# First scores of a head in four column tiles, and the values' key tiles dealt anew to the four quadrants

### What does this kernel compute?

```python
q, k = rope(q), rope(k)                              # 32 heads, 16 dimensions
gate = einsum('bshd,bnhd->bhsn', q, kmean)           # 32 chunks of 64 keys
allowed = the 4 best chunks of each query, causal    # its own chunk among them
scores = einsum('bshd,bthd->bhst', q, k) * scale
scores = where(allowed, scores, NEG)
p = softmax(scores)
o = einsum('bhst,bthd->bshd', p, v)
o = o * rsqrt(mean(o * o) + eps) * o_norm_weight * sigmoid(g)
out = x + o @ Wo.T + experts(x)
```

### What does the change do?

The first group of scores of each head (`g == 0`) is computed as four matmuls of 32 keys each, one in each column tile, in place of one of 128 keys; the correction on the own chunk is split likewise. In TensorE's loop the second group of values moves from the next iteration to the end of its own, the third stays in the next between the first and the second piece, and `max_rows` moves ahead of the third piece. `QUAD` gives ten of the sixteen key tiles another column tile. On VectorE the maxima of a head are finished earlier: their two small operations go around the first pieces in another order, the first of them at the end of the iteration before.

```diff
-QUAD = {1: 0, 2: 1, 3: 2, 4: 3, 5: 0, 0: 1, 9: 2, 6: 1, 7: 2, 10: 3, 8: 3, 11: 3, 12: 2, 13: 0, 14: 0, 15: 1}
+QUAD = {1: 0, 2: 1, 3: 2, 4: 3, 5: 0, 0: 2, 9: 3, 6: 2, 7: 1, 10: 1, 8: 0, 11: 3, 12: 2, 13: 3, 14: 1, 15: 3}
...
-PV_LAST = {14, 15, 12, 11}
+PV_LAST = {[j for tiles in PV_ORDER for j in tiles if QUAD[j] == r][-1] for r in range(4)}
...
                 dst = s2_pair(i)
+                if g == 0:
+
+                    for j in PV_ORDER[0]:
+                        at, (q0, q1) = TILE_AT[j][1], q_range(j)
+                        for r in range(4):
+                            k0 = j * P + 32 * r
+                            mm = pe.matmul(dst[32 * r:32 * r + 32, at:at + q1 - q0], kstack[:, h % RING, k0:k0 + 32],
+                                           qstack[:, h, q0:q1], start=True, stop=(j > 1), tile_position=(0, 32 * r))
+                        if j == 1:
+                            for r in range(4):
+                                mm = pe.matmul(dst[32 * r:32 * r + 32, at + P:at + 2 * P], idb[:, 32 * r:32 * r + 32],
+                                               own_sb[:, 1, :], start=False, stop=True, tile_position=(0, 32 * r))
+                    mm.then_inc(s2_done, 1)
+                    return
...
                 if h + 2 < NH:
                     piece(h + 2, 0)
                 if h >= 1:
-                    values(h - 1, 1)
+                    values(h - 1, 2)
                 if h + 2 < NH:
                     piece(h + 2, 1)
-                if h >= 1:
-                    values(h - 1, 2)
                 if h < NH:
                     scores(h, 1)
                     scores(h, 2)
-                if h + 2 < NH:
-                    piece(h + 2, 2)
                 for what, i in uses:
                     if what == "max":
                         max_rows(i)
                 if h + 2 < NH:
-                    piece(h + 2, 3)
+                    piece(h + 2, 2)
...
                 if h < NH:
                     values(h, 0)
+                if h + 2 < NH:
+                    piece(h + 2, 3)
+                if h < NH:
+                    values(h, 1)
                 if h + 2 < NH:
                     piece(h + 2, 4)
...
             for n in range(1, NP_):
                 piece(1, n)
+            maxima_own(1)
...
                 if h + 2 < NH:
                     piece(h + 2, 0)
                 if h + 1 < NH:
-                    maxima_own(h + 1)
+                    maxima(h + 1)
                 if h + 2 < NH:
                     piece(h + 2, 1)
-                if h + 1 < NH:
-                    maxima(h + 1)
...
+                if h + 2 < NH:
+                    maxima_own(h + 2)
```

### Where does the old version spend its time?

The page is one execution under the profiler, slowest core; times in us unless marked ns, Lnnn a source line. Parts: engine busy times, 40 slices in busy tenths (PEclk is TensorE's granted clock), DMA queues, the critical chain, the costliest instruction groups (busy, mean ns, idle before and its releaser), DMA issues.

```text
span 323.2 us, 7966 instructions; the slowest of 8 cores (313.2 to 323.2 us)
## 1 busy us (share of the span) xinstructions
PE 304.5 (94%) x3162; PEld 210.3 (65%) x3162; DVE 228.2 (71%) x660; ACT 183.5 (57%) x266; POOL 102.5 (32%) x84
## 2 busy tenths in 40 slices
PE   6679989999999999988979999999999999999975
PEld 6256768888788878783346566666656565666644
DVE  2194894971989548981798687877788788877443
ACT  4032437054143266541267888888878788888860
POOL 0000678374569944255090010200021040511020
PEclk9779998988999889997999999999999999999999
DMA  7990292998705839999013322332233233231001
GB/s 161 293 311 24 84 304 69 237 248 224 201 1 159 207 91 162 270 211 297 16 55 95 97 67 85 100 100 80 71 99 98 58 95 100 62 88 52 4 0 65
DMA packets 22372, 40.75 MB, mean 126 GB/s; under 512 B 4176, under 2 KB 12112, under 8 KB 21600
## 3 DMA queue, kind: packets, MB, share of 16 engines
q1 hardware_dynamic: 22336, 40.25, 46.3%
HBM read 32.64 MB, written 7.60 MB: 124 GB/s over the span
## 4 chain that ended last, share of the span: by engine, by line
PE 77%; DMA 9%; DVE 5%; issue 3%; ACT 2%; POOL 1%; SPq 1%; DVEq 0%
PE ps L774 14%; PE ps L790 13%; PE ps L804 12%; PE ps L665 11%; PE ps L693 8%; DMA k_parts<-arena 4%; PE ps L899 3%; DMA arena<-wb 3%; DMA vall<-wqkv 3%; PE ps L618 2%; PE ps L651 2%; PE ps L677 2%; PE ps L748 2%; PE ps L757 2%; PE ps L965 2%
## 5 line engine op out<-in xcount | busy, mean ns | idle before, releaser
L1186 ACT ACTIVATE arena<-ps 128x1024 f32<-128x1024 f32 (+1 forms) x96 | 87.9, 917 | 10.2 <-PE ps L790 7.3
L1490 DVE TENSOR_REDUCE arena<-ps 128x1 f32<-128x512 f32 x96 | 62.8, 684 | 20.4 <-PE ps L774 20.4
L774 PE MATMUL ps<-kstack,qstack 127*32 127x512 bf16 x640 | 71.7, 388 | 0.1
L804 PE MATMUL ps<-arena,vall 128*17 128x256 f32 (+3 forms) x1024 | 64.4, 306 | 0.1
L1486 DVE CUSTOM_DVE_ANT_0 ps<-ps,tri_sb 128x512 f32<-128x512 f32 x64 | 44.5, 697 | 16.3 <-PE ps L774 16.3
L790 PE MATMUL ps<-qstack,kstack 128*128 128x256 bf16 (+3 forms) x512 | 51.6, 237 | 0.0
L790 PEld LDWEIGHTS ps<-qstack,kstack 128*128 128x128 bf16 x512 | 35.6, 97 | 17.6 <-issue 12.5
L804 PEld LDWEIGHTS ps<-arena,vall 128*17 128x17 f32 x1024 | 37.4, 96 | 9.5 <-ACT arena L1186 1.2
L774 PEld LDWEIGHTS ps<-kstack,qstack 127*32 127x32 bf16 x640 | 22.6, 93 | 27.2 <-DVE arena L1490 17.4
L472 POOL TENSOR_SCALAR maskq<-arena 128x256 bf16<-128x256 f32 x7 | 7.5, 1068 | 72.1 <-DVE arena L1458 71.9
L1328 DVE TENSOR_TENSOR xl<-qstack,xh 128x512 fp32r<-128x512 f32 x16 | 15.0, 985 | 20.3 <-ACT xh L1034 20.3
(11 more groups left out here) (172 smaller groups left out, 530.8 us busy)
## 6 DMA issues: line engine op xcount, KB each, us to landing
k_parts<-arena SPq DMA_DIRECT2D x16, 384.0 KB, 6.3
kstack<-k_parts SPq DMA_DIRECT2D x32, 192.0 KB, 3.2
qstack<-x SPq DMA_DIRECT2D x4, 1024.0 KB, 11.0
kstack<-k_parts SPq DMA_DIRECT2D x32, 128.0 KB, 3.0
qstack<-xt SPq DMA_DIRECT2D x3, 1024.0 KB, 15.5
arena<-rope SPq DMA_DIRECT2D x4, 512.0 KB, 13.3
kstack<-k_parts SPq DMA_DIRECT2D x32, 64.0 KB, 2.9
qstack<-xt SPq DMA_DIRECT2D x4, 256.0 KB, 4.7
```

The lines of the kernel that those rows point to most:

```text
L774: mm = pe.matmul(o, qstack[0:P - 1, h, q0:q0 + 32], kstack[0:P - 1, h % RING, key:key + BW], start=True, stop=True, tile_position=(0, at))
L804: mm = pe.matmul(PV[32 * r:32 * r + VW, q0:q1], v4[:, h, j, :], prob[:, i % PROBS, at:at + q1 - q0], start=(j in PV_FIRST), stop=(j in PV_ ...
L1186: nc.scalar.activation(prob[:, i % PROBS, 0:WIDTH[g]], s2_pair(i)[:, 0:WIDTH[g]], ACT.Exp, scale=float(HD) ** -0.5).then_inc(exp_done, 1)
L1490: nc.vector.tensor_reduce(mxp[:, h % 2, n:n + 1], S1[i % 2], AX.X, ALU.max).then_inc(s1_read, 1)
```

### What were the times without the change?

| | |
|---|---|
| median time (2 runs, 324.6 and 327.53) | 326.06 us |
| profiled execution, time | 325.02 us |
| profiled execution, span of its slowest core | 323.2 us |
| TensorE (PE) busy | 304.5 us, 94% |
| VectorE (DVE) busy | 228.2 us, 71% |
| ScalarE (ACT) busy | 183.5 us, 57% |
| GpSimd (POOL) busy | 102.5 us, 32% |
| granted TensorE clock, mean of the slowest core | 0.960 |

### What happened to the run time?

New time over old: 0.966, so faster.

The changed kernel takes 314.91 us (median of 11 runs, 311.55 to 319.05), the kernel before 325.30 us beside it (10 runs): a ratio of 0.966 with a 95% interval of 0.960 to 0.972, 10.4 us by the medians and some 11 us by the ratio.

What follows compares the result with a forecast made beforehand. The prediction took TensorE to set the pace of the loop over heads. Tiling's 9 us and the spread's 3 us made 12, less 2 for counter-effects gave 10 us, hence 316 us, range 309 to 324.

Steps and rivals of the forecast that it cites:

- TensorE alone sets the pace of the loop: Loop over heads: TensorE sets the pace, busy all 20.00 us from 200 to 220 us, ScalarE 16.94, VectorE 15.28.
- Tiling the first scores saves 0.19 + 0.10 us a head, 9 us in 32 heads: Around each head's first scores: both changes between tiled and whole array go, 0.29 us x 32 heads, or 9 us.
- The new spread saves 0.1 us a head, 3 us: Fullest column tile, values and maxima's rows: some 64 columns of four passes fewer, 0.1 us per head or 3 us.
- 832 columns as today's load of the fullest column tile: Fullest column tile after the change: carries values and maxima's rows of 832 columns' worth, some 64 less than before.
- The move of the second values fills the time between pieces: Second group's values, moved into their head, put work between fourth and fifth pieces, where VectorE has to read; no size given.
- ScalarE nearly full, 2 us off: ScalarE in the loop: two exponentials of 1.02 us and more per head, nearly full at 4.0 us; part of 2 us off.
- The way to the other side, TensorE waiting in each head for the second exponential: Second values behind their exponential: TensorE waits 0.35 us a head, 11 us, ending at 327 or 330; slower by over 2%: 0.06.
- 12 us less 2: Whole loop: gains of 9 us from tiling and 3 us from spread, less 2 us for counter-effects, giving 10 us.

### Why the time was forecast right, with two steps of the reasoning wrong

The forecast was 316 us, in a range of 309 to 324; the time was 314.91 us.

**The main cause: neither part does it alone.** The second group of values left the stretch between a head's first and second scores, and the first scores became tiled. By the heads' lengths in the traces the loop gained 10.8 us. Tiling alone brought 2.5 us of them (324.50 us in all, beside 326.77 for the kernel before). The new order and spread with whole first scores brought 5.2 us (320.55 us). That leaves 3.1 us that exist only when both are there. Taking the order away from the changed kernel cost 6.9 us, taking the tiling away 5.6, and taking the new spread away 1.6. Of the order's 6.9 us, 5.7 came with TensorE's new order of values and pieces, about as much as the tiling is worth. Its main move is that of the second values; the third values' move ahead of the second piece and the fourth piece's behind the first values belong to it and weren't measured apart.

**How the parts hang together.** In the kernel before, the first scores started 0.40 us after the fifth piece and were held from two sides for the same time. One is the change between tiled pieces and whole scores: with whole first scores in the new order the step is 0.41 us, though ScalarE's copy of the maxima's rows had ended 0.34 us before. The Trainium skill ("TensorEngine Tiling (Array Packing)", Tiling Modes, Key Properties) says that changing the tiling mode drains TensorE; by that rule the step belongs to the change of mode, and this trace agrees. The other is a chain through ScalarE: second scores, exponential 1.02 us, copy 0.58 us, and 0.11 us later the next head's first scores. With the tiling alone the step stays at 0.39 us. With that copy also split, so that the needed half ends earlier, it fell to 0.23 us. In the changed kernel these weights again load 0.11 us after the copy's end (208.45), but the step is already down to 0.22 to 0.23 us, so both ends come together there; whether a split copy would gain anything in it is not shown:

```profile
207.87 0.58 ACT L1173 COPY qstack<-ps 32x512 bf16<-32x512 bf16 x1
...
208.56 0.13 PEld L794 LDWEIGHTS ps<-qstack,kstack 128*32 128x32 bf16 x4
208.62 0.36 PE L794 MATMUL ps<-qstack,kstack 128*32 128x256 bf16 x4
```

**Why moving the second values helps.** A head is made of two stretches. The one from the second scores to the next first scores holds the chain through ScalarE; it takes 2.48 us in the kernel before (209.29 to 211.77) and 2.51 in the changed one (206.11 to 208.62), and didn't shrink. The other, what TensorE does between the first and the second scores, went from 1.91 us (207.38 to 209.29) to 1.48 (204.63 to 206.11). It took 1.83 us with the tiling alone, 1.81 with the new spread too, 1.57 with TensorE's new order of values and pieces added, and 1.48 with the maxima earlier as well. This is the next head's first scores in the kernel before:

```profile
211.77 0.27 PE L790 MATMUL ps<-qstack,kstack 128*128 128x256 bf16 x1
```

The second values went from this part into the time in which TensorE had been waiting for ScalarE and, ahead of the fifth piece, for VectorE. In heads in which VectorE also picks chunks, the last piece before the second scores waits for VectorE in the old order (0.23 us ahead of the weights at 242.62 below). In the old order a block of values followed that piece, and VectorE went without work meanwhile: with tiling and split copy, 0.89 us idle ahead of the reduction. In the changed kernel the block stands ahead of the piece, and the idle time is 0.37 us. This is read from the timelines; no run changes VectorE's picking alone. They show VectorE, and in the first that piece's weights, of the kernel with the split copy and of the changed kernel:

```profile
242.48 0.69 DVE L1505 CUSTOM_DVE_ANT_0 ps<-ps,tri_sb 128x512 f32<-128x512 f32 x1
242.62 0.10 PEld L775 LDWEIGHTS ps<-kstack,qstack 127*32 127x32 bf16 x4 [0.23 <-DVE arena L1509]
...
243.17 0.69 DVE L1505 CUSTOM_DVE_ANT_0 ps<-ps,tri_sb 128x512 f32<-128x512 f32 x1
...
244.83 0.69 DVE L1509 TENSOR_REDUCE arena<-ps 128x1 f32<-128x512 f32 x1 [0.89 <-PE ps L775]
```

```profile
239.99 0.69 DVE L1500 CUSTOM_DVE_ANT_0 ps<-ps,tri_sb 128x512 f32<-128x512 f32 x1
...
240.67 0.69 DVE L1500 CUSTOM_DVE_ANT_0 ps<-ps,tri_sb 128x512 f32<-128x512 f32 x1
...
241.79 0.69 DVE L1504 TENSOR_REDUCE arena<-ps 128x1 f32<-128x512 f32 x1 [0.37 <-PE ps L774]
```

Point by point:

- *TensorE alone sets the pace of the loop.* Wrong, and this is the step that failed first. It was busy all 20 of 20 us, but part of that was waiting that the matmul records cover. ScalarE's chain held a plain head as much as the change of mode did, and, by the timelines, VectorE's a head with picking.
- *Tiling the first scores saves 0.19 + 0.10 us a head, 9 us in 32 heads.* The sizes were nearly right for the changed kernel: 0.18 and 0.08 to 0.09 us a head. The step of multiplying them by 32 and giving them to the tiling alone was wrong: alone it saved 0.09 us a head and 2.5 us, and taken from the changed kernel 5.6 us.
- *The new spread saves 0.1 us a head, 3 us.* Right for a plain head: 0.11 us. It was 1.6 us over the loop, since heads with picking gained nothing. The forecast also gave 832 columns as today's load of the fullest column tile. That was the load before; it is 768 now (values of 640 and 128 for the maxima's rows).
- *The move of the second values fills the time between pieces.* It was given no price, and with the two moves that go with it in TensorE's order it was worth 5.7 us, as much as the tiling.
- *ScalarE nearly full, 2 us off.* Its busy time did rise, to 18.32 of 20 us; in a plain head it sits idle only for 0.23 us ahead of the first exponential. What this took off the gain was not measured.
- *The way to the other side, TensorE waiting in each head for the second exponential.* It didn't happen: from 190 to 300 us the weight loads of all values waited 0.4 us for ScalarE.

So 12 us less 2 came near the measured 11 by luck: a term too large for the tiling and a missing one for the order made up for each other.

### What carries over to other kernels?

Before pricing a gap on the busiest engine, list everything that its next instruction needs and when each was ready: if two things end within 0.02 us of one another, as here the switch (a step of 0.41 us by itself) and ScalarE's copy (0.39 us), removing one brings little and removing both brings the whole wait (the step falls to 0.23 us). When an engine waits inside a loop, look for the chain through the others (scores, exponential, copy, next scores) and move independent work out of its own share of that chain into the time in which it waits. Price such moves by the stretch that they leave, and separately for iterations in which another engine has more to do.

### What did the runs show of the hardware that wasn't expected?

- A wait shown as "issue" on TensorE can be a wait on ScalarE. With tiled first scores and the old order, under either spread, the weights came 0.11 us after the end of the 0.58 us copy, and they came earlier when the copy was split. In the kernel before the 0.11 us is there too, but the change of mode would have held them as long; and with whole first scores in the new order "issue" stood for that change, 0.34 us after the copy.
- Column tiles don't keep to the order of the program among each other. In the changed kernel the third values stand ahead of the second piece, and two matmuls of this piece start before the last values do (timeline of TensorE):

```profile
201.60 0.41 PE L774 MATMUL ps<-kstack,qstack 127*32 127x512 bf16 x2
201.64 0.22 PE L818 MATMUL ps<-arena,vall 128*17 128x64 f32 x1
201.68 0.38 PE L774 MATMUL ps<-kstack,qstack 127*32 127x512 bf16 x1
201.70 0.28 PE L818 MATMUL ps<-arena,vall 128*17 128x64 f32 x2
```

- Splitting the first scores into four tiles, 480 more matmuls and weight loads in the whole run, costs nothing that shows: from the first scores to the next piece it is 0.50 us where the whole array, with the change back to tiles behind it, took 0.58.
